# Graph layer with slice attention: shifts as one-column operations, and half of a low-part subtraction moved from GpSimd to VectorE

## The edit

The shift of y, minus mean times root, was one operation over the two columns of a pair with two tensor inputs; it becomes two operations of one column each, with the root as a scalar operand for each partition and -1 as an immediate. wL was one GpSimd subtraction over both tiles of a pair (1024 columns); now GpSimd takes the first tile's 512 columns, and VectorE the second tile's, as the last operation of its step. A semaphore of its own releases TensorE's sums over the second tile and the next use of w's buffer.

```diff
--- before.py
+++ after.py
@@ -790,6 +790,7 @@
             w_ready = sem("w_ready")
             wH_ready = sem("wH_ready")
             wL_ready = sem("wL_ready")
+            wL1_ready = sem("wL_second_tile_ready")
             w_turned = sem("w_turned")
             wT_ready = sem("wT_ready")
             sums_in = sem("token_sums_in")
@@ -881,7 +882,7 @@
                     if inside(n, PAIRS):
                         at_least(pool, sums_in, n - 1)
                         pool.wait_ge(wH_ready, n + 1)
-                        pool.tensor_tensor(wL[:, r2, :], w[:, r2, :], wH[:, r2, :].bitcast(F32),
+                        pool.tensor_tensor(wL[:, r2, 0:HG], w[:, r2, 0:HG], wH[:, r2, 0:HG].bitcast(F32),
                                            ALU.subtract).then_inc(wL_ready, 1)
                     n, r2, r4, gslot, t0 = at_pair(turn, j, 3)
                     if inside(n, PAIRS):
@@ -895,6 +896,7 @@
                     if inside(n, PAIRS):
                         at_least(pool, w_turned, 2 * n - 2)
                         at_least(pool, wL_ready, n - 1)
+                        at_least(pool, wL1_ready, n - 1)
                         pool.wait_ge(erec_ready, n + 1)
                         pool.tensor_tensor(heads(w[:, r2, :]), heads(e[:, r2, :]),
                                            erec[:, r2, :].unsqueeze(2).to_broadcast([P, 2 * HEADS, SLICES]),
@@ -923,8 +925,10 @@
                     if inside(n, PAIRS):
                         at_least(v, y_ready, n - 1)
                         v.wait_ge(pow_ready, n + 5)
-                        v.scalar_tensor_tensor(shift2[:, r2, :], mv[:, (j - 5) % 2, 1, :, 0], -1.0,
-                                               roots[:, r4, 2:4], ALU.mult, ALU.mult).then_inc(shift2_ready, 1)
+                        for t in range(2):
+                            last = v.tensor_scalar(shift2[:, r2, t:t + 1], mv[:, (j - 5) % 2, 1, t, 0:1],
+                                                   roots[:, r4, 2 + t:3 + t], -1.0, ALU.mult, ALU.mult)
+                        last.then_inc(shift2_ready, 1)
                     n, r2, r4, gslot, t0 = at_pair(turn, j, 4)
                     if inside(n, PAIRS):
                         v.wait_ge(x1_ready, n + 1)
@@ -983,6 +987,12 @@
                         v.wait_ge(yTH_ready, n + 1)
                         v.tensor_tensor(yTL[:, r2, :], bank[BY][:, :], yTH[:, r2, :].bitcast(F32),
                                         ALU.subtract).then_inc(yTL_ready, 1)
+                    n, r2, r4, gslot, t0 = at_pair(turn, j, 8)
+                    if inside(n, PAIRS):
+                        at_least(v, sums_in, n - 1)
+                        v.wait_ge(wH_ready, n + 1)
+                        v.tensor_tensor(wL[:, r2, HG:2 * HG], w[:, r2, HG:2 * HG], wH[:, r2, HG:2 * HG].bitcast(F32),
+                                        ALU.subtract).then_inc(wL1_ready, 1)
 
                 run_steps(v, PAIRS, LAG, U, 2, step)
 
@@ -1082,6 +1092,8 @@
                             if t == 0:
                                 pe.wait_ge(yL_ready, n + 1)
                                 pe.wait_ge(wL_ready, n + 1)
+                            else:
+                                pe.wait_ge(wL1_ready, n + 1)
                             end = isinstance(n, int) and n == PAIRS - 1 and t == 1
                             cols = slice(t * HG, (t + 1) * HG)
                             for k in range(KC):
```

## The program it belongs to

```python
# x: 50000 x 256; 12500 edges; 8 heads of 64, 64 slices for each head
x = x + gnn(layernorm(x))        # neighbour mean, [x, mean] @ W + b, relu, row normalised
y = layernorm(x)
fx_mid, x_mid = y @ W_fx + b_fx, y @ W_x + b_x              # by head
w = softmax((x_mid @ W_slice + b_slice) / temp)             # slice weights: 8 x 64 for each node
slice_token = einsum("bhnc,bhng->bhgc", fx_mid, w) / (w.sum(nodes) + 1e-5)
q, k, v = slice_token @ W_q, slice_token @ W_k, slice_token @ W_v
out_slice = softmax(q @ k.T * SCALE) @ v
x = x + einsum("bhgc,bhng->bhnc", out_slice, w) @ W_out + b_out
```

## The kernel as it stood

| | |
|---|---|
| median of 3 runs | 2674.48 us (2673.99 to 2678.35) |
| profiled execution | 2675.1 us, span 2673.3 us |
| busy in the span | PE 95%, DVE 87%, POOL 72%, ACT 70% |
| middle stage | about 380 to 2100 us of the span |
| granted TensorE clock from 400 to 2000 us | 1.00 |
| one pair in the middle stage | about 8.74 us |

### One profiled run, no edit

How to read it: one execution, slowest core, us unless ns; L and a number is a source line. 1 busy time by engine, 2 the same in 40 slices (tenths; PEclk the granted TensorE clock), 3 DMA queues, 4 the chain that set the end, 5 groups by cost and what they waited for, 6 DMA issues and landing times. The chain is left out here.

```text
span 2673.3 us, 55042 instructions
## 1 busy us (share of the span) xinstructions
PE 2552.8 (95%) x14793; PEld 2191.0 (82%) x14793; DVE 2330.9 (87%) x4861; ACT 1866.0 (70%) x3638; POOL 1911.4 (72%) x1651
## 2 busy tenths in 40 slices
PE   6888769999999999999999999999999899999999
PEld 5666658888888888888888888888887688888888
DVE  5666479999999999999999999999998488888888
ACT  2444468888888888888888888888887233333332
POOL 4888659999999999999999999999999100000000
PEclk8999989999999999999999999999999899999999
DMA  7994234344343343343443443433432599999996
GB/s 252 344 354 152 73 127 158 143 157 151 140 156 152 146 157 144 146 157 144 154 155 141 151 155 143 157 149 141 157 145 96 225 366 375 374 375 375 378 372 258
DMA packets 152302, 541.14 MB, mean 202 GB/s; under 512 B 18527, under 2 KB 20011, under 8 KB 152254
## 3 DMA queue, kind: packets, MB, share of 16 engines
q1 hardware_dynamic: 141388, 515.48, 50.7%
q0 software_dynamic: 9408, 24.25, 3.0%
q10 hardware_dynamic: 1458, 0.84, 0.1%
HBM read 272.39 MB, written 269.57 MB: 203 GB/s over the span
## 5 line engine op out<-in xcount | busy, mean ns | idle before, releaser
L1278 PE MATMUL banks<-MLH,wTH 128*128 128x512 f32 x1568 | 550.5, 394 | 2.4 <-DVE MLH L1333 2.4
L884 POOL TENSOR_TENSOR wL<-w,wH 128x1024 fp32r<-128x1024 f32 x196 | 471.3, 2405 | 2.8 <-ACT wH L1022 2.7
L1370 ACT ACTIVATE wTH<-wTg 128x2048 fp32r<-128x2048 f32 x98 | 187.7, 1916 | 367.7 <-PE banks L1279 367.7
L1279 PE MATMUL banks<-MLH,wTL 128*128 128x256 f32 x1568 | 438.2, 279 | 0.0
L899 POOL TENSOR_TENSOR w<-e,erec 128x1024 f32<-128x1024 f32 x196 | 374.6, 1911 | 0.3 <-DVE erec L979 0.3
L1278 PEld LDWEIGHTS banks<-MLH,wTH 128*128 128x128 f32 x1568 | 294.5, 188 | 73.1 <-DVE MLH L1333 2.9
L1072 PE MATMUL banks<-CL,yTH 128*128 128x512 f32 x784 | 325.1, 415 | 4.1 <-DVE yTL L984 4.0
L1090 PE MATMUL banks<-wL,yH 128*128 128x512 f32 (+1 forms) x784 | 326.2, 416 | 2.7 <-POOL wL L884 2.7
L1092 PE MATMUL banks<-wH,yL 128*128 128x512 f32 (+1 forms) x784 | 312.0, 398 | 0.0
L1094 PE MATMUL banks<-wH,yH 128*128 128x512 f32 (+1 forms) x784 | 309.5, 395 | 0.0
L1073 PE MATMUL banks<-CH,yTL 128*128 128x512 f32 x784 | 309.1, 394 | 0.0
(11 more groups left out here) (212 smaller groups left out, 6920.7 us busy)
## 6 DMA issues: line engine op xcount, KB each, us to landing
wT_s<-wT SPq DMA_DIRECT2D x196, 512.0 KB, 3.1
wTg<-wT_s SPq DMA_DIRECT2D x98, 1024.0 KB, 7.2
nbr<-fill SPq DMA_DIRECT2D x98, 512.0 KB
ns<-nbr SPq DMA_DIRECT2D x98, 512.0 KB, 4.9
x_s<-x SPq DMA_DIRECT2D x98, 512.0 KB, 2.7
x1g<-x_s SPq DMA_DIRECT2D x98, 512.0 KB, 8.9
xs<-in_x SPq DMA_DIRECT2D x97, 512.0 KB, 3.8
out_x<-res SPq DMA_DIRECT2D x97, 512.0 KB, 5.8
```

The source lines that it names most:

```text
L884: pool.tensor_tensor(wL[:, r2, :], w[:, r2, :], wH[:, r2, :].bitcast(F32), ALU.subtract).then_inc(wL_ready, 1)
L1278: pe.matmul(to[:, :], wTH[:, r, at], MLH[:, k, :], start=(k == 0), stop=False)
L1279: last = pe.matmul(to[:, D:2 * D], wTL[:, r, at], MLH[:, k, D:2 * D], start=False, stop=(k == HC - 1))
```

## Timing with the edit

New time over old: 1.006, so slower.

| | before | after |
|---|---|---|
| median | 2674.53 us (2673.99 to 2678.35) | 2691.51 us (2687.01 to 2692.6) |
| ratio | | 1.006, 95% interval 1.0047 to 1.0073 |
| span of the profiled execution | 2673.3 us | 2690.6 us |
| busy in the span: PE, DVE, POOL, ACT | 95%, 87%, 72%, 70% | 96%, 88%, 66%, 69% |

A forecast was written before the change was run, and what follows sets the result against it. The prediction took TensorE, 8.74 us a pair, to bound the kernel; the GpSimd-VectorE loop summed to 8.72, with signalling perhaps 8.76, costing at most about 4 us over 196 pairs: 2678 us, between 2664 and 2725.

The forecast's parts named there:

- TensorE as the floor: Middle stage: TensorE's matmuls fill all 300 us, 8.74 us a pair, so relief of GpSimd buys nothing.
- The shift held by GpSimd: VectorE's two-column shift, 1.07 us, waits until GpSimd's x1 ends; with scalar operands about 0.25 us for both shifts.
- The loop: GpSimd squares to x1, then VectorE's subtraction, shifts and statistics: 8.72 us a pair, with signalling perhaps 8.76.
- no change: Whole kernel: loop costs at most 0.02 us a pair, about 4 us; 2678 us, within 0.2%, chance 0.45.
- The feared way to slower: VectorE's subtraction, asked after w begins, waits 1.90 us; in one pair of eight 47 us, 2721 us; slower 0.40.

## Afterwards

### Why the prediction was nearly right, and what it mis-sized

**The main cause.** The change lost 17 us because VectorE's new subtraction reads two tensors in SBUF, the engines' common memory, and stands still until GpSimd's addition into x1 ends; VectorE's statistics come behind it, and their end releases GpSimd's next turn. That closed chain takes 8.84 us for each of the 196 pairs, where TensorE needs 8.74. With a sum along the rows of the same 512 columns, which has a single SBUF input, in the subtraction's place, the kernel took 2667.61 us, and TensorE did 1785 matmuls in 300 us of the middle stage, as in the kernel before (1784), against 1767 after the change. The sum is no lighter: it took 0.68 us, and so did the subtraction itself in the first pair, where x1 had 0.07 us left, in place of the 1.05 us of the later ones. And yTL, a subtraction on as many columns with one input in PSUM, TensorE's result memory, started inside x1 and took 0.63 us.

**TensorE as the floor: right.** The prediction said that TensorE bounds the stage at 8.74 us a pair and that relief for GpSimd buys nothing. With the sum in the subtraction's place GpSimd idled 1.1 us a pair, and TensorE did its matmuls no faster than in the kernel before. The busy shares of the kernel before alone leave little between the engines: from 900 to 1200 us GpSimd was at 97%, VectorE at 95%, TensorE at 100%.

**The shift held by GpSimd: right.** The prediction read it from two columns taking 1.07 us and ending with x1. As one-column operations they take 195 ns each and run beside GpSimd. With the subtraction moved and the shift left as one operation, that operation fell into w and ended with it (1401.71 and 1401.70 us in that trace), and the kernel took 2779.81 us. The one-column shifts alone changed nothing (2673.75 us, ratio 0.9998, 0.9987 to 1.0009), because VectorE's next operation needs x1, and VectorE then waited for it, 0.8 us a pair.

**The loop: right in its members, 0.08 us short in its sum, and that made "no change" wrong.** The prediction summed the chain from GpSimd's squares round to its next squares and came to 8.76 us; the trace after the change shows 8.84:

| part of the loop | predicted us | after, us |
|---|---|---|
| GpSimd, squares to wL | 3.11 | 3.13 |
| half of wL | 1.20 | 1.25 |
| x1 | 1.31 | 1.30 |
| subtraction and first statistics, from x1's end to the shifts | 1.59 | 1.53 |
| shifts | 0.25 | 0.22 |
| second statistics and aggregation | 1.26 | 1.23 |
| from the aggregation's end to the squares | 0.04 | 0.18 |

The step that failed is the last term: the prediction allowed 0.04 us for signalling between the two engines, and the hand-over from VectorE's aggregation (ends at 1415.53) to GpSimd's squares (1415.71) alone takes 0.18. In the trace before it could not be seen, because GpSimd was still at w when the aggregation ended, and its squares waited for nobody. Half of wL is dearer than half of its time by 0.05 us. The remaining terms together came out 0.11 us below the forecast and hide part of this, which is luck. With a floor of 8.74 us, 0.02 us of excess became 0.10, and the forecast loss of 4 us became 17 (0.10 us for 196 pairs would be 20): within the range of 2664 to 2725 us, but not the "within 0.2%" that the prediction named as likeliest.

**The feared way to slower: real, but 0.5 us off here.** The prediction named it: VectorE asks after x1 has ended, and waits for the whole of w. In the trace after the change it asks at 1412.05, 0.5 us ahead of x1's end, and it is let in ahead of w, which is drawn out (its 1911 ns became 2362 in the mean). With 768 columns on VectorE and 256 on GpSimd it asked 0.08 us too late, and the kernel took 2976.47 us. With 256 on VectorE and 768 on GpSimd it asked 1.06 us ahead of x1's end, waited longer, and the kernel took 2744.89 us.

The Trainium skill, in "SBUF — State Buffer", section "Who interferes with whom", says that a VectorE instruction with two SBUF inputs contends with a GpSimd instruction that reads SBUF, and that one with at most one SBUF input, outside the two-port modes, does not. The traces agree: the subtraction took 1.05 us, of which 0.5 was the rest of x1; a sum along the rows of as many columns took 0.68 us, and the x1 that ran beside it kept its 1.31 us.

### What to carry to other kernels

In these runs, work that moved from GpSimd to VectorE and read two SBUF tensors was paid as its own time plus what was left of the GpSimd instruction in progress (0.55 + 0.5 us after the change): look up in the timeline which instruction that is, and follow both engines round until the chain closes. Compare that sum with the floor including the hand-overs (0.18 us here), which a trace hides wherever the receiver arrives late. A tiny operation with a long busy time, here two columns in 1.07 us, can be a wait; taking it away pays only if the next operation isn't waiting for the same thing.

### What the runs showed that was not expected

The order in which the two engines get at SBUF had a sharp edge here. The VectorE operation that was already waiting went in between two GpSimd instructions that followed each other without a pause: x1 ended at 1412.55, w's record began at 1412.51, and yet w was the one that was drawn out, by 0.45 us in the mean of 102 pairs (by 0.19 with 256 columns on VectorE). When VectorE, with 768 columns, came 0.08 us after w had begun, it waited until w had run its whole 1.91 us. The wait grew from 0.5 us to 1.8 (from 1405.46, when it was asked for in that run, to w's end at 1407.29), which is 1.3 of the 1.58 us by which a pair grew (8.84 to 10.42 us).
